# The second stage in two parts: all expert values first, all attention behind them

## The edit

The second stage first computes the values of all tokens and then does the attention of all sequences. Tokens are taken 128 at a time over sequence borders (14 tiles in place of 16). The two groups of four experts of a head have a sum each (`acc[:, 0]`, `acc[:, 1]`), ScalarE scales the first expert of each, VectorE adds three, and one VectorE addition joins the halves of a whole tile; the sums go to DRAM (`vscr`) and come back by sequences in part two. Seven PSUM banks serve the units. Value gates are made for 2 to 4 tiles at a time in part one, output gates in part two. VectorE copies q, k and the transposed attention out of PSUM in place of ScalarE. The q/k weights are loaded and split in part one and not at the end of the first stage. Six of eight blocks of the third stage's weights are loaded and split in part two, as are its first chunk and first gates.

```diff
+TB = 128
+NTB = B * S // TB
+V_GROUPS = ((0, 2), (2, 6), (6, 10), (10, 14))
+O_GROUPS = ((0, 4), (4, 8), (8, 12), (12, 14))
+X2_RING = 5
+V_BANKS = 7
+LG_AT = 9
+O_EARLY = 6
...
+def load_weights(sp, dr, t, h):
+    sp.dma_start(t["ow_full"][h][:, :, 1], dr["ow"][:, E * h:E * h + E]).then_inc(t["o_in"][h], 16)
+def weight_high(act, a, t, h):
+    act.wait_ge(t["o_in"][h], 16)
+    a.copy(t["ow"][:, E * h:E * h + E, 0], t["ow_full"][h][:, :, 1]).then_inc(t["o_hi"], 1)
...
-                if b == B - 2:
-                    sp.wait_ge(s["st_sc"], UN * b)
-                    for i in range(N_QKW):
-                        sp.dma_start(*qk_piece(t, dr, i)).then_inc(t["qkw_in"][i], 16)
...
+        order = [(i, n) for i, n0 in ((0, 0), (1, 0), (0, NU // 2), (1, NU // 2)) for n in range(n0, n0 + NU // 2)]
+        order += [(i, n) for i in range(2, NTB) for n in range(NU)]
...
+            for i in range(n_late):
+                late_low(i)
+            for p in range(NP):
+                normalise(2 * p)
+                normalise(2 * p + 1)
+                if p < O_EARLY:
+                    o_low(p)
...
+            def first(i, n):
+                h, half = units[n]
+                act.wait_ge(s["vp"], place[i, n] + 1)
...
+                e = 4 * half
+                a.activation(acc[i % 2][:, half, h], PS[:, bank(i, n), 0:P], ACT.Copy,
+                             scale=gate[:, H * (i - V_GROUPS[group(i)][0]) + h, e:e + 1]).then_inc(s["v0"], 1)
...
+            def unit_pair(i, q):
+                for k in range(1, 4):
+                    for j in range(2):
...
+                        if k == 1:
+                            dve.wait_ge(s["v0"], place[i, n] + 1)
+                        else:
+                            dve.wait_ge(s["acc"], summed(place[i, n]) - 2 * (4 - k))
...
+                        v.scalar_tensor_tensor(out=acc[i % 2][:, half, h], in0=PS[:, bank(i, n), k * P:(k + 1) * P],
+                                               scalar=gate[:, H * (i - V_GROUPS[group(i)][0]) + h, e:e + 1],
+                                               in1=acc[i % 2][:, half, h], op0=ALU.mult, op1=ALU.add).then_inc(s["acc"], 1)
+            def halves_sum(i):
+                dve.wait_ge(s["acc"], 3 * projected(i))
+                v.tensor_tensor(acc[i % 2][:, 0], acc[i % 2][:, 0], acc[i % 2][:, 1], ALU.add).then_inc(s["v_sum"], 1)
...
+            def unit(i, n):
+                h, half = units[n]
...
+                old = place[i, n] - V_BANKS
+                if old >= 0:
+                    pe.wait_ge(s["acc"], summed(old))
...
+                for k in range(KD):
+                    for l, r in ((1, 0), (0, 1), (0, 0)):
+                        m = mm(PS[:, bank(i, n)], x2r[:, i % X2_RING, l, k], expert_columns(r, k, h, half * 512), start=(c == 0), stop=(c == 5))
...
+            for i, n in order:
+                unit(i, n)
+                if i == 0 and n == 2:
+                    logits(0)
+                if n == LG_AT and opens(i + 1):
+                    logits(group(i + 1))
+            for m in range(NQ):
+                project(0, m)
+            for p in range(NP):
+                more = p + 1 < NP
+                scores(2 * p)
+                scores(2 * p + 1)
+                if more:
+                    project(p + 1, 0)
+                    project(p + 1, 1)
+                if p:
+                    transposes(2 * p - 1)
+                if more:
+                    project(p + 1, 2)
+                if p:
+                    context(2 * p - 1)
...
+                transposes(2 * p)
...
+                context(2 * p)
+                if o_group(p) is not None:
+                    gate_transposes(o_group(p))
+            transposes(B - 1)
+            context(B - 1)
```

More of the change, by code:

```diff
@@ new lines, in attend_block @@
+        x2a = [sb(f"x2a{i}", [128, 2, KD, 2, S], F32R) for i in range(2)]
+        G = GB * H
+        lg = sb("lg", [128, G, E]); ex = sb("ex", [128, G, E]); l2 = sb("l2", [128, G, E])
+        ea = sb("ea", [128, G, E]); eb = sb("eb", [128, G, E]); oh1 = sb("oh1", [128, G, E])
+        gate = sb("gate", [128, G, E])
+        gm, gr, rank, route = t["gm"], t["gr"], t["rank"], t["route"]
+        nm, nms, den, rden = t["nm"], t["nms"], t["den"], t["rden"]
+        x2r, acc, sel_hi, sel_lo, sel_full = t["x2r"], t["acc"], t["sel_hi"], t["sel_lo"], t["sel_full"]
@@ new lines, in load_values, with store_context @@
+            def load_values(b):
+                if b < 2:
+                    for i in range(2):
+                        sp.wait_ge(s[f"v_out{i}"], 16 * NTB // 2)
+                else:
+                    sp.wait_ge(s["cxp"], 2 * (b - 1))
+                sp.dma_start(vb[b % 2][:].rearrange("p h d -> p (h d)"), dr["vscr"][S * b:S * b + S]).then_inc(s[f"vb_in{b % 2}"], 16)
+            def store_context(b):
+                for i in range(2):
+                    sp.wait_ge(s["cs"], 2 * b + i + 1)
+                    sp.dma_start(dr["cscr"][:, 4 * i:4 * i + 4, S * b:S * b + S], cs[:, 4 * i:4 * i + 4]).then_inc(s["c_out"], 16)
@@ L878, in _ @@
-            run(sp, step)
-            sp.wait_ge(s["gT_out"], 16 * B)
+            for i in range(2, X2_RING):
+                load_x2(i)
+            for i in range(N_QKW):
+                k, c = i % KD, (i // KD) * H * P
+                sp.dma_start(qk_full[:, k, c:c + H * P], dr["qkw"][:, k, c:c + H * P]).then_inc(t["qkw_in"][i], 16)
+            load_pair(0)
+            load_pair(1)
+            for i in range(NTB):
+                if i and i + X2_RING - 1 < NTB:
+                    load_x2(i + X2_RING - 1)
+                if i:
+                    store_values(i - 1)
@@ L880, in _ @@
+            store_context(B - 1)
+            sp.wait_ge(s["gT_out"], 16 * len(O_GROUPS))
             sp.wait_ge(s["c_out"], 32 * B)
@@ new lines, in exponentials, with context @@
+            def exponentials(b, i):
+                act.wait_ge(s["nms"], 2 * b + i + 1)
+                if i == 0 and b >= 2:
+                    act.wait_ge(s["attTp"], 2 * (b - 1))
+                for h in range(4 * i, 4 * i + 4):
+                    a.activation(att[b % 2][:, h], PS[0:S, 2 + 2 * (b % 2) + i, (h % 4) * S:(h % 4 + 1) * S], ACT.Exp,
+                                 bias=nms[:, b % 2, h:h + 1], scale=scale, accum_out=den[:, b % 2, h:h + 1]).then_inc(s["exp"], 1)
+            def context(b):
+                for i in range(2):
+                    act.wait_ge(s["cxp"], 2 * b + i + 1)
+                    if i == 0 and b:
+                        act.wait_ge(s["c_out"], 32 * b)
+                    a.copy(cs[:, 4 * i:4 * i + 4], PS[:, 6 + i, 0:4 * S].rearrange("p (m s) -> p m s", m=4)).then_inc(s["cs"], 1)
@@ L925, in pre @@
[L925 to L944, removed]
-                                 scale=scale, accum_out=den[:, h:h + 1]).then_inc(s["exp"], 1)
@@ L972, in _ @@
-            pre(0, 0, False)
-            run(act, step)
+            logits(0)
+            late_high(0)
+            for i, n in order:
+                first(i, n)
+                if i == 0 and n == 3:
+                    late_high(1)
+                if i == 1 and n == 0:
+                    late_high(2)
+                if n == LG_AT + 1 and opens(i + 1):
+                    logits(group(i + 1))
+                if n == 12 and 2 <= i < 2 + N_QKW:
+                    qkw_high(i - 2)
+            for p in range(NP):
+                if p:
+                    context(2 * p - 2)
+                exponentials(2 * p, 0)
+                exponentials(2 * p, 1)
+                exponentials(2 * p + 1, 0)
+                if p:
+                    context(2 * p - 1)
+                exponentials(2 * p + 1, 1)
+                if p in (0, 2, 4, 6):
+                    o_logits(p // 2)
+                if p < O_EARLY:
+                    weight_high(act, a, t, p)
@@ new lines, in _, with then, first_choice @@
+            count = [0]
+            def then(ins):
+                count[0] += 1
+                ins.then_inc(s["gs"], 1)
+                dve.wait_ge(s["gs"], count[0])
+            def first_choice(n, logit):
+                m, r = H * n, spread(rank[:], 1, H * n)
+                v.tensor_scalar(ex[:, 0:m], ex[:, 0:m], 1.0, None, ALU.add)
+                then(v.tensor_reduce(gm[:, 0, 0:m], logit, AX.X, ALU.max))
+                then(v.tensor_tensor(ea[:, 0:m], logit, spread(gm[:, 0, 0:m], 2, E), ALU.is_equal))
+                then(v.reciprocal(ex[:, 0:m], ex[:, 0:m]))
+                then(v.tensor_tensor(eb[:, 0:m], ea[:, 0:m], r, ALU.mult))
+                then(v.tensor_reduce(gm[:, 1, 0:m], eb[:, 0:m], AX.X, ALU.max))
+                then(v.tensor_tensor(oh1[:, 0:m], eb[:, 0:m], spread(gm[:, 1, 0:m], 2, E), ALU.is_equal))
@@ L1063, in _, with qk_copy @@
-            gates(0)
-            for i in range(1, n_late):
-                c = slice(i * E * P, i * E * P + E * P)
-                dve.wait_ge(s[f"late_in{i}"], 16)
```

(193 more changed lines are left out.)

490 lines of the change are left out of this document (206 added, 284 removed).

## What the kernel has to compute

```python
H, E, P, K = (8, 8, 128, 2)          # heads, experts, head width, experts chosen
gate_v = _get_sel_gate(x, sel_v_w, rs)   # sigmoid of logits, best 2 of 8, normalised; zero elsewhere
gate_o = _get_sel_gate(x, sel_o_w, rs)
q = jnp.einsum('bsd,hpd->bhsp', x, q_w.reshape(H, P, D))
k = jnp.einsum('bsd,hpd->bhsp', x, k_w.reshape(H, P, D))
xv = jnp.einsum('bsd,hedp->bshep', x, v_w.reshape(H, E, D, P))
v = jnp.einsum('bshep,bshe->bhsp', xv, gate_v)
att = jax.nn.softmax(jnp.einsum('bhqp,bhkp->bhqk', q, k) * SCALE, axis=-1)
ctx = jnp.einsum('bhqk,bhkp->bqhp', att, v)
weighted = ctx[:, :, :, None, :] * gate_o[..., None]
out = jnp.einsum('bshep,hepd->bsd', weighted, o_w.reshape(H, E, P, D))
```

## Baseline

| | before |
|---|---|
| median of 3 runs | 1360.09 us (1358.48 to 1362.53) |
| the profiled execution's own time; its span | 1359.2 us; 1357.3 us |
| TensorE busy | 1170.1 us, 86% of the span |
| VectorE busy | 937.8 us, 69% |
| ScalarE busy | 471.1 us, 35% |
| GpSimd busy | 195.5 us, 14% |
| L1357 and L1358, output matmuls | 896 and 896 |
| L1054, VectorE's scaled adds | 896, 246.4 us busy, 129.9 us idle before them |

### One profiled run, no edit

One profiled execution on the slowest core, in us unless ns is written; L12 is line 12 of the kernel. 1 busy time (PEld: TensorE's weight loads), 2 busy tenths in 40 slices (PEclk: granted clock), 3 DMA queues, 4 the chain that ended last, 5 costly groups with the idle time before them and its releaser, 6 DMA issues. The chain is left out here.

```text
span 1357.3 us, 24150 instructions
## 1 busy us (share of the span) xinstructions
PE 1170.1 (86%) x7888; PEld 982.7 (72%) x7888; DVE 937.8 (69%) x2148; ACT 471.1 (35%) x1139; POOL 195.5 (14%) x178
## 2 busy tenths in 40 slices
PE   3577777887776699999999999999937999999998
PEld 2466666676654678787878787878726788888887
DVE  5646666666753766666666666666649988898897
ACT  2234344343433323232323232323224344344343
POOL 4212322223221320000000000000035200000000
PEclk9778999888988899999999999999969999999999
DMA  6655666666551310101010101010248466756753
GB/s 128 116 94 123 118 106 134 116 131 114 116 111 53 125 38 10 49 21 37 20 37 21 37 22 36 22 36 22 92 169 286 166 226 227 232 193 224 222 188 116
DMA packets 148161, 147.12 MB, mean 108 GB/s; under 512 B 48364, under 2 KB 143232, under 8 KB 147072
## 3 DMA queue, kind: packets, MB, share of 16 engines
q1 hardware_dynamic: 148096, 146.27, 41.5%
HBM read 106.37 MB, written 15.65 MB: 90 GB/s over the span
## 5 line engine op out<-in xcount | busy, mean ns | idle before, releaser
L1357 PE MATMUL ps<-c_ow,c_wh 128*128 (+1 forms) x896 | 322.0, 403 | 35.8 <-DVE c_wl L1306 35.8
L1054 DVE SCALAR_TENSOR_TENSOR b_vacc<-ps,b_gate,b_vacc 112x128 f32<-112x128 f32 x896 | 246.4, 344 | 129.9 <-ACT b_vacc L955 82.2
L1358 PE MATMUL ps<-c_ow,c_wl 128*128 (+1 forms) x896 | 253.8, 283 | 0.0
L1357 PEld LDWEIGHTS ps<-c_ow,c_wh 128*128 128x128 f32 x896 | 171.4, 191 | 80.6 <-issue 37.9
L1135 PE MATMUL ps<-v_hi,b_x2v 128*112 128x512 f32 x640 | 210.9, 398 | 0.0
L524 DVE TENSOR_REDUCE a_nm<-ps 112x2 f32<-112x750 f32 x128 | 119.8, 936 | 131.3 <-PE ps L655 129.6
L1288 ACT CAST c_wh<-ps 128x512 fp32r<-128x512 f32 x224 | 130.9, 587 | 196.3 <-DVE ps L1312 163.1
L1312 DVE TENSOR_TENSOR ps<-c_cx,c_gb 128x512 f32<-128x512 f32 x224 | 171.0, 786 | 17.3 <-DMA c_gb<-gscr 17.1
L400 ACT ACTIVATE a_pf<-ps 125x448 f32<-125x448 f32 x192 | 101.8, 539 | 213.4 <-PE ps L682 213.0
L1358 PEld LDWEIGHTS ps<-c_ow,c_wl 128*128 128x128 f32 x896 | 172.4, 192 | 0.0
L1306 DVE TENSOR_TENSOR c_wl<-ps,c_wh 128x512 fp32r<-128x512 f32 x224 | 153.6, 688 | 24.0 <-ACT c_wh L1288 15.5
(11 more groups left out here) (154 smaller groups left out, 1736.1 us busy)
## 6 DMA issues: line engine op xcount, KB each, us to landing
c_gb<-gscr SPq DMA_DIRECT2D x56, 1024.0 KB, 5.0
a_kst<-a_kh SPq DMA_DIRECT2D x64, 188.0 KB
cscr<-b_cs SPq DMA_DIRECT2D x32, 224.0 KB, 2.5
c_stage<-in_ow SPq DMA_DIRECT2D x7, 1024.0 KB, 9.2
c_cx<-cscr SPq DMA_DIRECT2D x7, 1024.0 KB, 5.7
a_cst<-in_ctxT SPq DMA_DIRECT2D x16, 376.0 KB, 4.2
a_kst<-a_kl SPq DMA_DIRECT2D x32, 188.0 KB
v_lo_full<-in_vw SPq DMA_DIRECT2D x16, 320.0 KB, 3.6
```

Of the source, the lines that this page charges most:

```text
L1054: ins = v.scalar_tensor_tensor(out=vacc[:, h], in0=PS[0:S, u % 4, k * P:(k + 1) * P], scalar=gate[:, G * odd + h, e:e + 1], in1=vacc[:, h] ...
L1357: mm(PS[:, 4 + 2 * slot + i], wh[q][:, e, r], ow[:, he], start=(first and e == 0), stop=False, skip_group_check=True)
L1358: m = mm(PS[:, 4 + 2 * slot + i, 0:D], wl[q][:, e, r], ow[:, he, 0], start=False, stop=False, skip_group_check=True)
```

## On the chip

Run time went down by 2.9%.

The changed kernel takes 1321.52 us (median of 4 runs, 1318.26 to 1328.21) against 1361.31 us before. The ratio is 0.9714, with a 95% interval of 0.9669 to 0.9758: 2.9% faster, about 40 us. The profiled execution took 1318.26 us, its span is 1316.5 us.

The account below looks back on a forecast made before the run. TensorE was taken to bound the changing stage: part one ends at 775 us, part two's 158 + 10 us brings it near 943 us, and the third stage's 342 us gives 1285 us, range 1250 to 1330 us.

Parts of the forecast that it names:

- 192 fewer save 45 us: Experts' matmuls in the second stage: 14 times 96 instead of 16 times 96, at 0.233 us each, worth 45 us.
- TensorE does pace part one: Part one, per tile: VectorE near 20 us against TensorE's 22.4 us, so TensorE narrowly sets the pace.
- The way to a slower kernel that was feared: VectorE sets both parts, 26 us per tile and 30 us per pair, giving 1408 us; chance of slower 0.05.
- forecast at 342 us: Third stage: 1792 matmuls need 322 us, plus 20 us for start and end, with weights, gates and chunk arriving earlier.
- the term for its start and end: Third stage: 20 us added to the 322 us of its matmuls.
- 14 us for its start and logits: Part one: begins near 448 us without projections and with stored activations; start and logits add 14 us.
- the end at 775 us: Part one: start near 448 us, 14 us for start and logits and 313 us of experts, ending at 775 us.
- the 158 us of other TensorE work left from the old stage: Part two: projections, scores, transposes and contexts, what remains of 516 us after 358 us, run one pair ahead.
- the added 10 us: Part two: added to 158 us because VectorE, now also with the copies, is nearly as full; end near 943 us.
- whether VectorE's busy time fits under TensorE's: Both parts: VectorE near 20 us against TensorE's 22.4 us per tile in part one, nearly as full in part two.

## Afterwards

### Why the prediction was right or wrong

**The main cause of the gain is the experts' matmuls that the larger token tile saves, and it was predicted rightly.** The forecast was that a matmul of 512 columns costs 0.233 us for 112 or 128 tokens, so that 192 fewer save 45 us. With 192 matmuls put back into the changed kernel, their results overwritten, part one, which computes the values, grew by 39 us and the program from 1322.6 to 1372.0 us, 0.7% slower than the kernel before the change. Some 10 us of that growth fell behind part one, where the instructions are the same, so the saving itself is about 39 us, and without it nothing is gained. TensorE does pace part one, busy 312.8 us of 317; VectorE was busy 229.7 us of it and set only waits of 1.4 us at three of the gate computations. The way to a slower kernel that was feared, VectorE setting both parts, did not occur. The larger tile's 39 us and the 17 us of the third stage's early weights are more than the 40 us gained; by that difference the rest of the change cost some 16 us, an estimate. No run has the larger tile in the old order, so what the order alone costs isn't measured.

**The third stage was forecast at 342 us and took 334.5 us, against 365 us before.** The mechanism was right, the term for its start and end was 20 us and turned out nearer 12. With all weights loaded and split in the third stage again, its first 30 us held 29 matmuls instead of 124 and the program took 1338.7 us. But the early weights are not free, which the forecast left out: they save 27 us in the third stage and cost 11 us in part two, the part with the attention.

**The start of part one was mis-sized.** The forecast gave 14 us for its start and logits and the end at 775 us; it ended at 787 us. TensorE stood 7.4 us until the first gates were made, with the seven PSUM banks filled by 42 matmuls, and three times 1.4 us for later gates. After the wait of 7.4 us the granted clock was 0.50 from 466 to 471 us, and 0.50 too at the start, from 446 to 451 us; after the waits of 1.4 us it stayed at 1.00.

**The step that failed is part two.** The forecast took the 158 us of other TensorE work left from the old stage, added 10 us, and got 168 us; it took 195 us, with TensorE busy 168.9 us and idle 26 us. The part lay 37 us above the 158 us. Some 11 us are waits that the added 10 us allowed for; three things fill the other 26 or so:

- About 10 us are GpSimd's subtractions for the low halves of the early weights. With these alone moved out of part two it took 183.6 us in place of 193.5 us (197.7 us in a second trace of the changed kernel). Each lasts 4.55 us, and some operations of VectorE stand still meanwhile: a 112x4 scaling took up to 4.0 us in place of 0.17 us. In the first trace half of the cost is TensorE's waiting, half its slower clock.
- About 10 us are the end. The last pair of sequences has no following projection to put between scores, softmax and contexts: from 955 to 982 us TensorE is busy 16.8 us of 27, and 4.4 us of the gap is one wait for VectorE's last output gates. In the old stage experts' matmuls stood there, and TensorE was idle 2.7 us of its last 37. No run moved this end, so its cost is read from the trace alone.
- About 6 us are TensorE work above the 158 us: without the subtractions it is still busy 163.6 us. The 158 us were what was left of the stretch from 476 to 992 us without the experts. The first pair's projections stand ahead of that stretch, from 450.3 to 462.6 us in the trace before, and so were left out; but TensorE's idle time in the stretch, 10 us from 478 us on, was counted in. That the remainder came so near is in part luck.

The forecast asked whether VectorE's busy time fits under TensorE's. It does, 138.9 us of 195. What counted was the order: while experts' matmuls stood between the attention steps, TensorE was idle 6.3 us of 415; with attention alone a late VectorE operation becomes a wait, and nearly every wait there names VectorE. That the experts had covered such lateness is argued from these traces; no run put them back between.

**The sizes were off by more than the total shows.** Part one was 12 us late, part two 27 us longer, the third stage about 7 us shorter: in all 31 us above the forecast of 1285 us in the profiled span. The median of 1321.5 us is near the upper end of the range of 1250 to 1330 us, and of a forecast gain of 75 us about 40 came.

**VectorE for the sum of the halves, and not GpSimd, is worth some 9 us in part one and about 5 us in all.** With the sum on GpSimd VectorE had 17 us less to do, but part one grew by 9 us and the program took 1327.1 us, against medians of 1321.5 and 1322.6 us of the changed kernel: GpSimd's additions of 2.4 us fell on the gate computations (a product took 2.50 us, where others of its size took 0.42 us), TensorE waited up to 2.9 us, and its clock fell. Fewer busy microseconds on an engine with slack bought nothing; the holds fell in the one place where TensorE waits for VectorE.

### What to carry to other kernels

When a stage that was bound by one engine is cut in two, its work that filled other work's latencies goes to one part only; price the other part by its chain and its last, unfilled round, and not by the busy time that is left. Work that is moved early to an idle engine isn't free if it holds up an engine on the chain: look for VectorE's smallest operations with a large mean, and at what GpSimd does in those microseconds. Putting the saved instructions back, with no effect on the result, is a cheap way to see whether a saving reaches the end.

### What the runs showed of the hardware

- A VectorE operation of 112x4 elements from SBUF to SBUF took 4.01 us in place of 0.17 us and ended with GpSimd's subtraction. A product of two SBUF inputs took 4.42 us in place of 0.68 us; a subtraction with one input from PSUM and one from SBUF was not held, 0.68 us.
- Cutting GpSimd's operation into eight pieces did not let VectorE in at the first boundary: held 3.64 us, against 4.01 us. A gate product was held 6.25 us, past the boundary between two GpSimd operations in a row.
- Behind three waits of TensorE of 1.66 to 1.68 us in the attention part its granted clock was 0.67 to 0.74 over 5 us, between the levels of 1.2 and 2.4 GHz (0.5 and 1.0). Behind two others of the same length it stayed at 1.00, as it did from 790 to 950 us with GpSimd's subtractions in eight pieces, where four waits for q/k copies were up to 1.7 us. Sixteen context matmuls took 2.88 us in a slow stretch and 2.01 us outside one. The Trainium skill's page "TensorE: Matmul & The Clock Gate", section "What's actually happening", says that the throttled clock is the default and activity releases it. The trace agrees as far as it goes: the falls come behind waits, and the clock is back at 1.00 from 880 us on while TensorE works.
- A part with the same instructions took 193.5, 197.7 and 205.1 us in three traces, in which GpSimd's operations fell at different places; without its subtractions it took 182.2 and 183.6 us.
